# Repeated values by ScalarE and transposes, halved last steps, and a new issue order in a four-layer kernel

## Chip, cores and metric

The kernel runs on all 8 cores of one Trainium2 chip; each core computes 2 of the 16 batch elements, and the cores don't talk to each other. The metric is the device time in microseconds of the slowest core. Engines are named as in the profile: PE (TensorE, matrix products), DVE (VectorE), ACT (ScalarE), POOL (GpSimd), SP (SyncE, which issues most transfers).

## What is computed

Four layers run one after the other on x (16, 128, 256), with ctx_2048 as the other input. Layers 0 to 2 are cross attentions: 32 query heads on 8 key heads with residual and layer norm; 16 heads of size 8 whose attention gives a mean and a standard deviation that scale a normed input; 16 heads of size 16 with a gated residual. Layer 3 is a recurrent block with 32 heads of size 8, on which the change mostly works:

```python
x5 = xn[:, :, None] + sx[:, :, None] * (maa_stack + xxx)      # five mixes: k, w, v, r, g
w = jnp.exp(-jnp.exp(time_decay + jnp.tanh(x5[:, :, 1] @ decay_w1) @ decay_w2))
r, k, v = ...                                                 # x5[3] @ Wr.T, x5[0] @ Wk.T, x5[2] @ Wv.T, per head
g = jax.nn.silu(x5[:, :, 4] @ Wg.T)
def step(s, rkvw):                                            # over the 128 tokens, s is 8 x 8 per head
    a = k_t[:, :, :, None] * v_t[:, :, None, :]
    out = jnp.einsum('bhk,bhkd->bhd', r_t, u * a + s)
    return (a + w_t[:, :, :, None] * s, out)
...
att = ((a4 - m) * jax.lax.rsqrt(var + EPS)).reshape(b, l, E) * gn_w + gn_b
x = x + att * g @ Wo.T
xn2 = _ln(x, ln2_w, ln2_b); sx2 = _token_shift(xn2, state[:, i0])
xk = xn2 + sx2 * ffn_maa_k; xr = xn2 + sx2 * ffn_maa_r
rr = jax.nn.sigmoid(xr @ ffn_Wr.T); kk = jnp.square(jax.nn.relu(xk @ ffn_Wk.T))
x = x + rr * (kk @ ffn_Wv.T)
```

## The kernel before

A core's two batch elements are two lanes, 0 and 1. Each lane owns four of the eight PSUM banks, its own buffers and its own semaphores. On each engine a lane's work is a sequence of steps (a Python generator that yields after each), and the string `ORDER[engine]` says, character by character, which lane issues its next step: `0`, `1`, or, on PE alone, `w`, a filler product into a free bank (L840) that keeps PE active while it would wait. Engines run their queues in order, so a step that waits holds everything behind it, the other lane's too. Everything is computed once per lane, with all 128 tokens (or 2 x 128 channels) on the partitions; there are no other loops over tiles than those over heads.

The places in layers 0 and 1 that matter: the residual of layer 0 on DVE with its statistics (L1294, L1201), the rsqrt on POOL (L1115), and the scaling (L1298, L1300); the eight maxima per lane of layer 1 over scores (DVE L1321, scores on PE L555); the exponentials (ACT L979, scores L572); the two sums of the input of layer 1 (ACT L971, L973).

Layer 3 keeps the state with channels on the partitions, (head, key index), and one column d of the state's value index at a time: a state column needs the value v[h, d] on all 8 partitions of head h. Before, the values are projected with channels on the partitions, copied by ACT (KV3, second half), and PE spreads them with two selection matrices per step (`values_of_two`, L758, four steps a lane, each 2 columns d, two banks in turn). DVE multiplies by the keys (L1444) and scans over time (L1448); POOL multiplies three of the four results by the receptance (L1156), DVE the last (L1467); PE sums over the key index and subtracts the mean over the head (L789). The bonus (the u term) is a product of receptance and key on DVE (L1453), its sum on PE (L782) and the product with the values on DVE (L1461, the step bon). Then ACT squares (L1062), PE gets the variance (L809), ACT takes the root behind a table load (L1065, L856), DVE inverts and spreads it (L1475, L1476, the step rb; the step att before it is L1472), PE turns it (L814), DVE multiplies (L1480), and PE projects (L805 for the shift term of the norm times the gate, L819 for the rest). DVE adds the residual (L1483, X4) and takes the statistics (L1201), POOL the rsqrt, and the second token shift follows (L1405, L1407). DVE forms the first input of the channel mix (L1489), POOL the second, the receptance's (L1164, L1166). The last products (all in the helper at L356) are hidden layer, receptance and output; ACT and DVE apply relu and square (L1073, L1075; L1492, L1494), ACT the tanh of the receptance (L1078), DVE forms the output (L1498, L1499), SP stores it, lane by lane.

Two of the lines that the steps rest on:

```python
last = mm(bank(1 + i % 2)[:, D * d:D * d + D], SEL[:, 2 * i + d, :], KV3[c][:, 1, :], start=True, stop=True)   # L758
tt(now[:, :, :, 1:T], vd[:, :, :, 0:T - 1], keys[:, None, :, 0:T - 1].broadcast_to([P, 2, NC, T - 1]), ALU.mult)  # L1444
```

## Time and profile before

| | |
|---|---|
| median of 3 runs | 164.8 us (164.6 to 165.32) |
| the profiled execution, its time | 164.76 us |
| its span, slowest core (cores 162.4 to 163.0) | 163.0 us |
| PE busy | 146.1 us (90%), 1263 instructions |
| DVE busy | 116.6 us (72%), 247 |
| ACT busy | 87.9 us (54%), 187 |
| POOL busy | 38.3 us (24%), 71 |
| granted TensorE clock | 1.00 on all cores |

The busy time of PE holds the fillers (28.5 us of it) and is modelled, since matmuls overlap; a stage is read by when the next instruction starts. An engine's queue is in order, so the idle time before an instruction, given in brackets with what ended it, is where the queue stood. Layers 0 to 2 end at about 107 us, the scans run from 121 to 144 us, and the second half of layer 3 takes the rest.

### The profile page before, as it was taken

The numbers are of one execution on the slowest core, as the hardware profiler recorded it, in microseconds if no ns is written. First come the engines' busy times: TensorE is split into PE (matmuls) and PEld (weight loads), VectorE is DVE, ScalarE is ACT, GpSimd is POOL, SyncE is SP. The second block draws the span as 40 slices with busy tenths as digits, with TensorE's granted clock in tenths as the row PEclk, the third lists the DMA queues.
The fourth block names the chain that finished last, engine by engine and source line by source line (L and its number), as shares of the span: only waits on it lengthen the run. The fifth ranks groups of instructions, "written<-read, shape, count | busy, mean of one in ns | idle before, by whom it ended". The sixth has DMA issues, their size and how long they took to land.

```text
span 163.0 us, 3187 instructions; the slowest of 8 cores (162.4 to 163.0 us)
## 1 busy us (share of the span) xinstructions
PE 146.1 (90%) x1263; PEld 94.5 (58%) x1263; DVE 116.6 (72%) x247; ACT 87.9 (54%) x187; POOL 38.3 (24%) x71
## 2 busy tenths in 40 slices
PE   6779888989999989899987969979999999988882
PEld 2456635646644454343534645548898889865571
DVE  5158999764799799950046987376769799987762
ACT  2429799986862356779995625622421705405220
POOL 8501010001000136710000000003444926302550
PEclk9999999999999999999999999999999999999999
DMA  4889999810000000000000000000000000000000
GB/s 151 163 246 239 127 271 296 263 75 2 4 0 0 0 4 0 2 4 0 0 4 0 0 4 0 0 4 4 0 0 0 4 0 0 0 0 4 0 32 32
DMA packets 3749, 7.89 MB, mean 48 GB/s; under 512 B 1075, under 2 KB 2323, under 8 KB 3350
## 3 DMA queue, kind: packets, MB, share of 16 engines
q1 hardware_dynamic: 3444, 7.64, 18.0%
q8 instruction: 10, 0.16, 0.4%
q10 hardware_dynamic: 290, 0.04, 0.1%
q14 instruction: 5, 0.04, 0.1%
HBM read 7.42 MB, written 0.26 MB: 47 GB/s over the span
## 4 chain that ended last, share of the span: by engine, by line
PE 44%; DVE 19%; issue 15%; ACT 11%; DMA 4%; POOL 4%; POOLq 1%; ACTq 0%; DVEq 0%
PE PB L356 9%; PE PB L840 4%; DMA IDH<-in_ident_h 4%; PE PB L572 4%; PE PB L579 4%; DVE NM L1235 3%; PE PB L729 3%; PE PB L380 2%; PE PB L385 2%; ACT PROB L979 2%; PE PB L758 2%; DVE PROB L1444 2%; ACT PROB L927 2%; POOL KT L1164 2%; PE PB L470 1%
## 5 line engine op out<-in xcount | busy, mean ns | idle before, releaser
L840 PE MATMUL PB<-OPEN 128*128 128x512 bf16 (+1 forms) x107 | 28.5, 354 | 1.4 <-DVE OPEN L1175 1.4
L1115 POOL TENSOR_TENSOR RSTD<-VE,NHALF 128x1 f32<-128x1 f32 x6 | 3.7, 609 | 77.0 <-DVE VE L1204 77.0
L979 ACT ACTIVATE PROB<-PB 128x512 f32<-128x512 f32 x32 | 17.2, 603 | 5.0 <-PE PB L572 4.9
L1321 DVE TENSOR_REDUCE NM<-PB 128x4 f32<-128x1024 f32 x16 | 18.6, 1218 | 0.0
L849 ACT ACTIVATE PB<-M 128x512 f32<-128x512 f32 (+1 forms) x18 | 14.0, 788 | 3.9 <-PE PB L392 2.8
L840 PEld LDWEIGHTS PB<-OPEN 128*128 128x128 bf16 x107 | 9.1, 101 | 9.9 <-issue 5.8
L849 ACT ACTIVATE OTT<-PB 128x512 f32<-128x512 f32 (+1 forms) x16 | 8.3, 517 | 8.7 <-PE PB L356 5.7
L356 PE MATMUL PB<-PROB,W 128*128 128x128 f32 (+2 forms) x88 | 12.1, 282 | 0.1
L380 PE MATMUL PB<-IDH,QN 128*128 128x128 f16 x96 | 7.1, 220 | 5.0 <-DVE QN L1210 2.5
L356 PEld LDWEIGHTS PB<-PROB,W 128*128 128x128 f32 (+2 forms) x88 | 10.4, 179 | 1.8 <-DVE PROB L1419 0.6
L1448 DVE TENSOR_TENSOR_SCAN PROB<-WS,PROB 128x512 f32<-128x512 f32 x8 | 10.5, 1308 | 0.3
L927 ACT ACTIVATE PROB<-PB 128x512 f32<-128x512 f32 x16 | 9.3, 598 | 2.0 <-PE PB L462 1.9
L1156 POOL TENSOR_TENSOR PROB<-PROB,OTT 128x512 f32<-128x512 f32 x6 | 8.8, 1480 | 6.6 <-DVE PROB L1448 6.6
L1235 DVE TENSOR_REDUCE NM<-PB 128x8 f32<-128x1024 f32 x8 | 9.5, 1218 | 0.2 <-PE PB L432 0.2
L380 PEld LDWEIGHTS PB<-IDH,QN 128*128 128x128 f16 x96 | 5.6, 98 | 6.9 <-DMA IDH<-in_ident_h 2.1
L572 PE MATMUL PB<-QT,KT 27*128 27x256 f16 x64 | 8.7, 273 | 0.7 <-ACT PROB L979 0.5
L579 PE MATMUL PB<-PROB,V 128*32 128x256 f32 x128 | 8.6, 385 | 0.5 <-ACT PROB L979 0.4
L1151 POOL TENSOR_TENSOR PROB<-PROB,XNT 128x256 f32<-128x256 f32 x8 | 6.8, 869 | 8.5 <-DVE PROB L1426 8.4
L856 ACT ACT_TABLE_LOAD x5 | 6.4, 1283 | 3.2 <-issue 3.1
L758 PE MATMUL PB<-OTT,SEL 128*128 128x256 f32 x32 | 7.9, 380 | 0.0
L789 PE MATMUL PB<-PROB,SEL 128*128 128x256 f32 x32 | 7.9, 379 | 0.0
L1343 DVE RECIPROCAL RS<-PB 128x32 f32<-128x32 f32 x2 | 0.7, 358 | 9.4 <-PE PB L385 9.4
(215 smaller groups left out, 306.3 us busy)
## 6 DMA issues: line engine op xcount, KB each, us to landing
W<-in_wall SPq DMA_DIRECT2D x1, 2272.0 KB
SEL<-in_sel SPq DMA_DIRECT2D x1, 1152.0 KB
W<-in_wall SPq DMA_DIRECT2D x1, 1024.0 KB, 12.7
XC<-in_xc_in SPq DMA_DIRECT2D x2, 256.0 KB, 8.0
FQ<-in_first_q SPq DMA_DIRECT2D x1, 384.0 KB, 4.0
FKV<-in_first_kv SPq DMA_DIRECT2D x1, 256.0 KB, 4.2
M<-in_masks SPq DMA_DIRECT2D x2, 128.0 KB, 6.2
CXT<-in_turned SPq DMA_DIRECT2D x1, 256.0 KB, 5.8
```

Of the source, the lines that this page charges most:

```text
L356: last = mm(dst, lhs[n], weights[n], start=(n == 0 and not biased), stop=(n == len(lhs) - 1 and bias is None))
L380: last = pe.transpose(dst[:, P * n:P * n + P], src[:, P * n:P * n + P], IDH[:, :])
L572: last = mm(bank(u % 2)[:, D * k:D * k + D], KT1[rows_, c, 4 * k + tt_, :], QT[rows_, c, tt_:8:4, :], start=True, stop=True)
L579: last = mm(PB[32 * jj:32 * jj + 32, 4 * c + 2 + tt_ // 2, D * (tt_ % 2):D * (tt_ % 2) + D], V1[:, c, H1 * half + 4 * tt_ + jj, :], PROB[: ...
L758: last = mm(bank(1 + i % 2)[:, D * d:D * d + D], SEL[:, 2 * i + d, :], KV3[c][:, 1, :], start=True, stop=True)
L840: mm(free, OPEN[:, 0:P], OPEN[:, 0:free.shape[-1]], start=True, stop=True)
L849: return act.activation(o, a, ACT.Copy, scale=scale)
L927: act.activation(PROB[:, c, u, :], bank(u % 2), ACT.Exp).then_inc(sem["exp_done0"], 1)
L979: act.activation(PROB[:, c, u % 8, :], bank(u % 2), ACT.Exp).then_inc(sem["exp_done1"], 1)
L1235: dve.tensor_reduce(NM[:, c, :].rearrange("p (k g) -> p g k", g=4)[:, g0:g0 + 2, 4 * half:4 * half + 4], pair(2 - 2 * (n % 2)).rearrange(" ...
L1321: dve.tensor_reduce(NM[:, c, 16 * a + 8 * p:16 * a + 8 * p + 8].rearrange("p (t u) -> p u t", u=4)[:, j0:j0 + 2, :], pair(2 * (n % 2)).rea ...
L1448: dve.tensor_tensor_scan(run, flat(WS[:, c]), run, 0.0, ALU.mult, ALU.add).then_inc(sem["sc3"], 1)
```

## The change

- Values: PE projects them with tokens on the partitions. ACT writes them from PSUM four times with each value repeated 8 times (VREP, 128 x 512, two columns d at a time), and once plain (VT). PE turns four 128 x 128 squares of VREP per step in place of the two selection products. VT is turned too (two squares), and ACT copies the result into KV3 for the bonus. The selection matrices for the values are gone from the input (SEL has 10 in place of 18).
- The output projection of layer 3 (L805, L819), the residual and its statistics, the last product (fv3) and the final two DVE operations are done in halves of 128 columns, the two halves of a product in two banks.
- Lane 1's second input of the channel mix is formed on DVE by two operations in place of POOL's three; lane 0's stays on POOL.
- The four order strings are new. In DVE's, among others: lane 1's residual of layer 0 stands before lane 0's seventh maximum of layer 1 (it stood behind it); lane 0's att and rb stand right behind lane 1's second scan (they stood behind and around its third); lane 0's product y stands before lane 1's last scan; lane 0's output stands behind lane 1's relu and square. In ACT's, the two sums of lane 1's input of layer 1 stand behind lane 0's tenth exponential (before: behind the fourth). In PE's, the output product of layer 0 of lane 1 stands before lane 0's seventh scores of layer 1, and lane 0's bonus sum stands behind lane 1's first spread values and receptance projection. There are 113 fillers in place of 107.

The diff, without the order strings, the tables of semaphores and the renumbering of SEL:

```diff
+        VREP = [[reuse(tile, c, 0, (2 * D,)) for tile in (QN0, KN0, QN2, KN2)] for c in range(B)]
         BON = [reuse(QN0, c, 0, (D,)) for c in range(B)]
+        VT = [reuse(KN1, c, 0, (D,)) for c in range(B)]
...
-                to_channels(bank(0)[:, 0:D], "v3", X5[c][:, MIX["v"]]).then_inc(sem["v3_p"], 1)
+                to_tokens(bank(0)[:, 0:D], "v3", X5[c][:, MIX["v"]]).then_inc(sem["v3_p"], 1)
...
                 def values_of_two(i):
 
-                    if i == 0:
-                        pe.wait_ge(sem["vch3"], at("vch3", 1))
+                    name, k = VREP3[i]
+                    pe.wait_ge(sem[name], at(name, k))
                     if i >= 2:
                         pe.wait_ge(sem["a3"], i - 1)
-                    for d in range(2):
-                        last = mm(bank(1 + i % 2)[:, D * d:D * d + D], SEL[:, 2 * i + d, :], KV3[c][:, 1, :], start=True, stop=True)
+                    for n in range(2 * NC):
+                        last = pe.transpose(bank(1 + i % 2)[:, P * n:P * n + T], VREP[c][i][:, P * n:P * n + P], ID[:, :])
                     last.then_inc(sem[VD3[i][0]], 1)
...
+                pe.wait_ge(sem["values3"], at("values3", 1))
+                turn_two(0, VT[c]).then_inc(sem["vt3_t"], 1)
+                yield
...
-                    mm(bank(2)[:, 0:D], GB[c][:, P * n:P * n + P], wcol("o3", n), start=(n == 0), stop=False)
+                    mm(bank(2)[:, 0:P], GB[c][:, P * n:P * n + P], wcol("o3", n, 0, P), start=(n == 0), stop=False)
...
+                for n in range(NC):
+                    mm(bank(0)[:, 0:P], GB[c][:, P * n:P * n + P], wcol("o3", n, P, D), start=(n == 0), stop=False)
+                yield
                 pe.wait_ge(sem["y3"], at("y3", 1))
-                for n in range(NC):
-                    last = mm(bank(2)[:, 0:D], YT[c][:, n, :], wcol("o3", n), start=False, stop=(n == NC - 1))
-                last.then_inc(sem["y3_o"], 1)
-                yield bank(0)
+                for half, k in enumerate((2, 0)):
+                    for n in range(NC):
+                        last = mm(bank(k)[:, 0:P], YT[c][:, n, :], wcol("o3", n, P * half, P * half + P), start=False, stop=(n == NC - 1))
+                    last.then_inc(sem["y3_o"], 1)
+                yield bank(3)
...
+                if c:
+                    pe.wait_ge(sem["xr3_last"], NC)
+                else:
+                    pe.wait_ge(sem["xr3"], at("xr3", 1))
                 to_tokens(bank(3)[:, D:2 * D], "fr3", XKR[c][:, 1]).then_inc(sem["ff1"], 1)
...
-                to_tokens(bank(0)[:, 0:D], "fv3", KK[c]).then_inc(sem["ff2"], 1)
+                for half in range(2):
+                    project(bank(half)[:, 0:P], [KK[c][:, n, :] for n in range(NC)],
+                            [wcol("fv3", n, P * half, P * half + P) for n in range(NC)]).then_inc(sem["ff2"], 1)
...
+                values = bank(0)[:, 0:D].rearrange("p (h d) -> p d h", d=S3)
+
+                def repeat_values(i):
+                    return copy(VREP[c][i].rearrange("p (d h k) -> p d h k", d=2, k=S3),
+                                values[:, 2 * i:2 * i + 2, :, None].broadcast_to([P, 2, H3, S3]))
+
                 act.wait_ge(sem["v3_p"], at("v3_p", 1))
-                copy(KV3[c][:, 1, :], bank(0)[:, 0:D]).then_inc(sem["vch3"], 1)
+                repeat_values(0).then_inc(sem["vrep3"], 1)
...
+                repeat_values(1).then_inc(sem["vrep3b"], 1)
+                yield
                 act.wait_ge(sem["r3_p"], at("r3_p", 1))
                 copy(R3[c], bank(3)[:, 0:D]).then_inc(sem["r3"], 1)
                 yield
+                repeat_values(2).then_inc(sem["vrep3c"], 1)
+                yield
+                repeat_values(3).then_inc(sem["vrep3c"], 1)
+                copy(VT[c], bank(0)[:, 0:D]).then_inc(sem["values3"], 1)
+                yield
                 act.wait_ge(sem["g3_p"], at("g3_p", 1))
                 act.activation(GT[c], bank(3)[:, D:2 * D], ACT.Tanh, scale=0.5).then_inc(sem["g3_sb"], 1)
+                yield
+                act.wait_ge(sem["vt3_t"], at("vt3_t", 1))
+                copy(KV3[c][:, 1, :], bank(0)[:, 0:D]).then_inc(sem["vch3"], 1)
...
                 rsqrt(RSTD[:, c, :], VE[:, c, :], "var3", "rstd3", 2)
                 yield
+                if c:
+                    return
...
-                dve.wait_ge(sem["y3_o"], at("y3_o", 1))
-                tt(X4[:, c, :], bank(2)[:, 0:D], X3[:, c, :], ALU.add).then_inc(sem["x4"], 1)
-                dve.wait_ge(sem["x4"], at("x4", 1))
-                yield from norm3(X4[:, c, :], 2)
+                for half, k in enumerate((2, 0)):
+                    part = X4[:, c, P * half:P * half + P]
+                    dve.wait_ge(sem["y3_o"], at("y3_o", half + 1))
+                    tt(part, bank(k)[:, 0:P], X3[:, c, P * half:P * half + P], ALU.add).then_inc(sem["x4"], 1)
+                    dve.wait_ge(sem["x4"], at("x4", half + 1))
+                    last = dve.bn_stats(STH[:, c, half, :], part)
+                then(last)
+                dve.memset(IDLE_DVE[:, 0:1], 0.0)
+                then(dve.bn_aggr(MV[:, c, :], STH[:, c, :, :]))
+                ts(VE[:, c, :], MV[:, c, 1:2], 1e-5, None, ALU.add).then_inc(sem["var3"], 1)
+                yield
+                dve.wait_ge(sem["rstd3"], 2)
+                ts(XH3[:, c, :], X4[:, c, :], MV[:, c, 0:1], RSTD[:, c, :], ALU.subtract, ALU.mult).then_inc(sem["xh3"], 1)
                 yield
                 shift(2, "ln2w", "ln2b", "sx4")
                 for n in range(NC):
                     stt(XKR[c][:, 0, n, :], SX[:, c, n, :], vec("fmk", n), XNT[:, c, n, 1:T + 1], ALU.mult, ALU.add).then_inc(sem["xkr3"], 1)
                 yield
+                if c:
+                    for n in range(NC):
+                        stt(XKR[c][:, 1, n, :], SX[:, c, n, :], vec("fmr", n), XNT[:, c, n, 1:T + 1], ALU.mult, ALU.add).then_inc(sem["xr3_last"], 1)
+                    yield
                 dve.wait_ge(sem["ff1"], at("ff1", 2))
                 ts(KK[c][:, 1, :], bank(1)[:, 0:P], 0.0, None, ALU.max).then_inc(sem["kk3b"], 1)
                 dve.wait_ge(sem["kk3b"], at("kk3b", 1))
                 tt(KK[c][:, 1, :], KK[c][:, 1, :], KK[c][:, 1, :], ALU.mult).then_inc(sem["kk3b"], 1)
                 yield
-                dve.wait_ge(sem["ff2"], at("ff2", 1))
                 dve.wait_ge(sem["tr3"], at("tr3", 1))
-                then(stt(TR[c], TR[c], 1.0, bank(0)[:, 0:D], ALU.add, ALU.mult))
-                stt(OUT[c], TR[c], 0.5, X4[:, c, :], ALU.mult, ALU.add).then_inc(sem["done"], 1)
+                for half in range(2):
+                    part = slice(P * half, P * half + P)
+                    dve.wait_ge(sem["ff2"], at("ff2", half + 1))
+                    then(stt(TR[c][:, part], TR[c][:, part], 1.0, bank(half)[:, 0:P], ALU.add, ALU.mult))
+                    last = stt(OUT[c][:, part], TR[c][:, part], 0.5, X4[:, c, part], ALU.mult, ALU.add)
+                last.then_inc(sem["done"], 1)
```

## Rows read from the trace of the kernel before

**Rows 1.** Busy us by stage: window, length, PE, PEld, DVE, ACT, POOL, clock, DMA.

```profile
119.00:130.00 11.00, 11.00 (x76) 9.95 (x75) 9.56 (x16) 3.91 (x12) 7.50 (x7) 1.00 0.01 1
130.00:144.00 14.00, 13.86 (x75) 11.99 (x73) 13.76 (x20) 4.37 (x12) 5.38 (x5) 1.00 0.00 0
...
152.00:163.00 11.00, 6.92 (x37) 4.95 (x35) 5.15 (x16) 2.35 (x7) 3.52 (x5) 1.00 0.07 24
```

**Rows 2.** DVE timeline, layers 0, 1: start, us, instruction, [idle before <-releaser].

```profile
54.34 0.42 DVE L1294 TENSOR_TENSOR XH<-PB,XC 128x256 f32<-128x256 f32 x1 [0.26 <-PE PB L356]
...
56.53 0.48 DVE L1300 SCALAR_TENSOR_TENSOR X<-XH,RSTD,BCR 128x256 f32<-128x256 f32 x1 [0.51 <-POOL RSTD L1115]
...
61.13 9.21 DVE L1321 TENSOR_REDUCE NM<-PB 128x4 f32<-128x1024 f32 x8
```

**Rows 3.** Timeline of ACT, layer 1, the block of exponentials.

```profile
72.30 6.32 ACT L979 ACTIVATE PROB<-PB 128x512 f32<-128x512 f32 x12
```

**Rows 4.** Timeline of PE: four transposes, then a selection step, each with its follower.

```profile
46.33 0.66 PE L385 MATMUL PB<-ID,OTT 128*128 128x128 f32 x4
46.82 0.27 PE L840 MATMUL PB<-OPEN 128*128 128x256 bf16 x1
...
120.03 1.03 PE L758 MATMUL PB<-OTT,SEL 128*128 128x256 f32 x4
120.89 1.05 PE L356 MATMUL PB<-PROB,W 128*128 128x128 f32 x8
```

**Rows 5.** Timeline of DVE, layer 3: mixes, products with keys, scans, bonus, residual.

```profile
119.41 0.69 DVE L1426 TENSOR_TENSOR PROB<-PB,SX 128x512 f32<-128x512 f32 x1 [2.34 <-PE PB L729]
...
124.89 0.59 DVE L1453 SCALAR_TENSOR_TENSOR RUK<-OTT,SMALL 128x128 f32<-128x128 f32 x2
...
129.75 0.42 DVE L1461 TENSOR_TENSOR QN<-OTT,PB 128x256 f32<-128x256 f32 x1 [0.79 <-PE PB L782]
...
132.94 1.23 DVE L1448 TENSOR_TENSOR_SCAN PROB<-WS,PROB 128x512 f32<-128x512 f32 x1
...
135.38 1.58 DVE L1448 TENSOR_TENSOR_SCAN PROB<-WS,PROB 128x512 f32<-128x512 f32 x1
...
136.89 1.60 DVE L1453 SCALAR_TENSOR_TENSOR RUK<-OTT,SMALL 128x128 f32<-128x128 f32 x2
...
145.56 0.42 DVE L1483 TENSOR_TENSOR X<-PB,X 128x256 f32<-128x256 f32 x1 [0.62 <-PE PB L819]
```

**Rows 6.** Timelines of ACT and POOL: passes of three sizes, table load, product.

```profile
59.26 1.01 ACT L849 ACTIVATE KT<-PB 128x1024 f16<-128x1024 f16 x1
...
104.83 0.60 ACT L849 ACTIVATE OTT<-PB 128x512 f32<-128x512 f32 x1 [1.11 <-PE PB L675]
...
135.88 0.38 ACT L1052 ACTIVATE V<-PB 128x256 f32<-128x256 f32 x1 [3.14 <-PE PB L356]
136.29 1.28 ACT L856 ACT_TABLE_LOAD   x1
...
137.04 1.29 POOL L1156 TENSOR_TENSOR PROB<-PROB,OTT 128x512 f32<-128x512 f32 x1 [1.16 <-DVE PROB L1448]
```

**Rows 7.** Timelines of DVE and PE, the tail of layer 3.

```profile
151.07 0.41 DVE L1483 TENSOR_TENSOR X<-PB,X 128x256 f32<-128x256 f32 x1
...
155.19 0.73 DVE L1489 SCALAR_TENSOR_TENSOR KT<-SX,SMALL,XNT 128x128 f32<-128x128 f32 x2
...
157.44 0.29 DVE L1492 TENSOR_SCALAR KN<-PB 128x128 f32<-128x128 f32 x1 [0.23 <-PE PB L356]
...
160.33 0.42 DVE L1499 SCALAR_TENSOR_TENSOR QN<-KN,X 128x256 f32<-128x256 f32 x1
...
157.84 1.13 PE L356 MATMUL PB<-W,KT 128*128 128x256 f32 x4 [0.45 <-POOL KT L1166]
```

**Rows 8.** The page's transfer slices (40 equal ones) and one transfer issue.

```profile
DMA  4889999810000000000000000000000000000000
...
SEL<-in_sel SPq DMA_DIRECT2D x1, 1152.0 KB
```

More of the change, by code:

```diff
@@ L88 @@
 ALONE = ("m0_in xc_in mx_in out_stored opened mask_set mask_odd m_split lo1k lo2k exp_scores0 exp_done0 pv_done0 "
-         "exp_scores1 exp_done1 pv_done1 exp_scores2 pv_done2 xh3 xh3_t xnt3 var3 rstd3 a3 sc3 dve pool").split()
+         "exp_scores1 exp_done1 pv_done1 exp_scores2 pv_done2 xh3 xh3_t xnt3 var3 rstd3 a3 sc3 xr3_last dve pool").split()
 PLACE = {name: 0 for name in ALONE}
@@ L97 @@
         _at += int(_n or 1)
+VREP3 = (("vrep3", 1), ("vrep3b", 1), ("vrep3c", 1), ("vrep3c", 2))
 VD3 = (("vd3", 1), ("vd3b", 1), ("vd3b", 2), ("vd3c", 1))
@@ L128, in build @@
         IDH = sb("IDH", [P, P], F16)
-        SEL = sb("SEL", [P, 2 * S3 + 2, P])
+        SEL = sb("SEL", [P, S3 + 2, P])
         HG = sb("HG", [P, B, NC, 2])
@@ L171, in build @@
         ST = sb("ST", [P, B, 6])
+        STH = sb("STH", [P, B, 2, 6])
         MV = sb("MV", [P, B, 2])
@@ L778, in sequence @@
                 yield
+                pe.wait_ge(sem["values3"], at("values3", 1))
+                turn_two(0, VT[c]).then_inc(sem["vt3_t"], 1)
+                yield
                 pe.wait_ge(sem["ruk3"], at("ruk3", 1))
                 pe.wait_ge(sem["gt3"], at("gt3", 1))
-                mm(bank(3)[:, 0:D], SEL[:, 2 * S3 + 1, :], flat(RUK[:, c]), start=True, stop=True).then_inc(sem["ruks3"], 1)
+                mm(bank(3)[:, 0:D], SEL[:, S3 + 1, :], flat(RUK[:, c]), start=True, stop=True).then_inc(sem["ruks3"], 1)
                 yield
@@ L788, in sums_of_two @@
                     for d in (2 * i, 2 * i + 1):
-                        last = mm(bank(0)[:, 0:D], SEL[:, S3 + d, :], flat(A3[c][:, d]), start=(d == 0), stop=(d == S3 - 1))
+                        last = mm(bank(0)[:, 0:D], SEL[:, d, :], flat(A3[c][:, d]), start=(d == 0), stop=(d == S3 - 1))
                     return last
+                pe.wait_ge(sem["vch3"], at("vch3", 1))
                 sums_of_two(0)
@@ L796, in sequence @@
                 pe.wait_ge(sem["bon3"], at("bon3", 1))
-                mm(bank(0)[:, 0:D], SEL[:, 2 * S3, :], BON[c], start=False, stop=False)
+                mm(bank(0)[:, 0:D], SEL[:, S3, :], BON[c], start=False, stop=False)
                 yield
@@ L808, in sequence @@
                 for n in range(NC):
-                    last = mm(bank(3)[:, 16 * n:16 * n + 16], SQ[c][:, P * n:P * n + P], SEL[:, 2 * S3 + 1, 0:P:S3], start=True, stop=True)
+                    last = mm(bank(3)[:, 16 * n:16 * n + 16], SQ[c][:, P * n:P * n + P], SEL[:, S3 + 1, 0:P:S3], start=True, stop=True)
                 last.then_inc(sem["gvar3"], 1)
@@ L1459, in sequence @@
                     if i == 2:
+                        dve.wait_ge(sem["vch3"], at("vch3", 1))
                         dve.wait_ge(sem["ruks3"], at("ruks3", 1))
@@ L1532 @@
     of = np.arange(P) % S3
-    pick = [same * (of == d)[:, None] for d in range(S3)]
     centred = [same * ((of == d)[None, :] - 1.0 / S3) for d in range(S3)]
-    sel = cat(pick + centred + [ident - same / S3, same], axis=1).astype(np.float32)
+    sel = cat(centred + [ident - same / S3, same], axis=1).astype(np.float32)
     mask0 = a["mask_Bx1xSxS2_ff0"].reshape(B_ALL, T, T)
```

9 lines of the change are left out of this document (4 added, 5 removed), and 6 rows, old and new, of the table SIGNALS.

## The prediction

> **What bounds the kernel now.** All 8 cores lie within 0.6 us of each other and the granted clock of TensorE is full everywhere (2.4 GHz, clock 1.00), so one core's trace will do. Its span is 163.0 us, the run 164.76 us (1.76 us lie around the span), the median of the runs 164.8; I sum against 164.8. I read the timeline of each engine first, because two lanes share every engine in a hand-written order, so that an engine's wait also holds the other lane. Then the busy time by stage: from 119 to 144 us VectorE (DVE) is busy 23.3 of 25 us and TensorE (PE) has hardly a gap, whereas from 152 on both are half idle: a chain of latencies [rows 1]. So layer 3 has two limits side by side up to about 145 us, and a tail of 18 us behind them.
>
> **Part 1, the order in layers 0 to 2.** Before, the residual of lane 1 in layer 0 waits 0.26 us for PE and its scaling 0.51 us for GpSimd's rsqrt (POOL); then lane 1's eight maxima run as one block of 9.21 us from 61.13 [rows 2]. The new DVE order puts one of lane 0's maxima (about 1.15 us, 9.21 / 8) between these two steps, and PE computes the product that they need ahead of the maxima's scores. The rsqrt is over before that maximum is, so both waits, 0.77 us, should go. What is late next is ACT: the exponentials of both lanes run as one block, 12 in 6.32 us from 72.30 [rows 3], and PE feeds them in its own order; ACT also gets the two sums of lane 1's input directly ahead of lane 0's last exponentials. I take 0.6 us of gain (bounds 0 and 0.8).
>
> **Part 2, the values.** Before, two state columns' values are spread over a head by two selection products: 4 passes of 256 columns, 0.86 us from one start to the next (120.03 to 120.89). Now ACT writes them repeated and PE turns four squares. The nearest row is four 128x128 turnings, 0.49 us (46.33 to 46.82) [rows 4]. Eight such steps save 8 x 0.37 = 2.96 us of PE; the new turning of the plain values, two squares a lane, gives back 2 x 0.25 us. PE has 2.5 us less to do. Half products of the output and of the last projection add nothing to PE: the same columns in two parts. The selection matrices are half a megabyte smaller; their transfer is the last of the load and the load ends before the tenth of 40 slices, at about 37 us, while their first use is at 120 us: nothing [rows 8].
>
> How much of 2.5 us arrives? DVE has to run the same instructions in this stage: from lane 1's first mix at 119.41 (after a wait of 2.34 us for PE that the new order doesn't shorten: every PE step ahead of that mix is still ahead of it) to 144.94, when it starts to wait for the residual, it idles 0.79 us in one place, before the bonus product [rows 5]. So PE's saving reaches the end only there, or where contention changes:
> - The bonus wait, 0.79 us. It ends with one PE product, in front of which the new order puts two more steps of lane 1 (0.49 and 0.9 us) and a turning (0.25), against four steps that are 0.37 cheaper: about even. I take 0.25 us of gain (0 to 0.79).
> - Contention with POOL. The two products of receptance and key take 0.59 us for lane 0 and 1.60 us for lane 1, where they lie beside a POOL product that runs from 137.04 to 138.33 [rows 5, 6]. That POOL product follows lane 1's second scan; the new order puts lane 0's normalisation (att, one PSUM operand, and rb) behind that scan and the two products later. I take 0.8 us of gain (0 to 1.0).
> - A wait that the change adds: rb of lane 0 needs the standard deviation from ACT, and it now stands ahead of lane 1's third scan on DVE's queue; all of lane 1's scans are queued behind it. From lane 1's first scan (132.94) DVE gets there in 135.38 + 1.58 - 132.94 = 4.02 us plus about 0.4 for att [rows 5]. The other way round: four turnings 0.5, gate product of eight passes 0.9, tanh 0.38, table load 1.28 and its dummy 0.2, square 0.4, variance product 0.4, root 0.3, and some 0.4 of hand-overs: 4.8 us [rows 4, 6]; the dummy, the root and the hand-overs are estimates from the half-size pass of ACT. Cost 0.35 us (0 to 1.0).
> Together 0.7 us earlier at the end of lane 1's last scan step (bounds: 1.0 later, 1.8 earlier).
>
> The Trainium skill bears on the second of these. Its page "SBUF — State Buffer" (section "Who interferes with whom") says that VectorE and GpSimd share one pair of ports, held for a whole instruction, and that a DVE instruction with two SBUF inputs meets a GpSimd instruction that reads SBUF. By it the 1.60 us are two SBUF inputs against POOL, att with one PSUM operand goes free, and the whole 1.0 us is saved; the sum would be 0.2 us better.
>
> The cost of the repeated copies on ACT: no row has ACT read PSUM in steps of 8 with each element written 8 times. Lower bound the half-size pass, 0.38 us; upper bound twice the elements, 1.01 us for 128x1024; nearest by elements written is 0.60 us for 128x512 [rows 6], which I take. Four of these, one further copy and the last one make about 3 us more ACT a lane. ACT is busy 8.3 of the 25 us [rows 1], which hides it: behind the repeats are queued lane 1's tanh for the decay, its exponentials and the gate, and each has some 2 us in hand.
>
> **Part 3, the tail.** T is the end of lane 1's last scan product, 144.94.
> - The 0.62 us wait of the residual of lane 0 goes, since its output product is now done before T [rows 5]. Only half of it comes through, because lane 1's square, variance, root, rb and turning run as a chain from T in any case: -0.3.
> - Halves of residual and statistics: DVE takes 0.41 us for 256 columns and 0.29 for 128 [rows 7], so two operations in halves cost 4 x 0.29 instead of 2 x 0.41: +0.3 a lane. DVE reaches lane 1's residual only after lane 0's shift, when both halves of the product are long there, so nothing is overlapped: +0.6 for the two lanes.
> - Second receptance input on DVE. Before: lane 1's first input is done at 155.19 + 0.73 = 155.92, PE waits for POOL's second and starts the receptance product at 157.84, and the last output operation ends at 160.33 + 0.42 = 160.75, 4.83 us after 155.92 [rows 7]. After: DVE's two products 0.73, hidden beside the hidden-layer product on PE (0.9, plus 0.1); relu and square 0.63; then, newly in front of it, the output of lane 0 in halves (1.2); then that of lane 1 (1.2): 1.0 + 0.63 + 2.4 = 4.05 us. PE alone would be ready at 3.45, so lane 0's output costs 0.6 here. Net -0.8.
> - The two stores now follow each other by 1.2 us instead of 3.5: +0.1 (0 to 0.3).
> Tail: -0.3 + 0.6 - 0.8 + 0.1 = -0.4 us (bounds +0.4 and -1.0).
>
> Sum: 164.8 - 0.6 - 0.7 - 0.4 = 163.1 us.
>
> **The rivals.**
> - TensorE was the limit: its 2.5 us come through whole in place of the 0.7. For it: PE is busy 24.9 of the 25 us. Against it: DVE's single wait of 0.79 us. 164.8 - 0.6 - 2.5 - 0.4 = 161.3 us. Chance 0.12.
> - The gains are swallowed: ACT and PE hold the exponentials in layer 1 where they were (0), contention moves to other instructions of DVE (0), rb costs its 0.35 and the bonus gains 0.25, the tail 0.2. 164.7 us, no change. For it: DVE has just as many instructions, four of them more by the halves. Chance 0.22.
> - Slower, by one mechanism: the repeated copies on ACT's queue. If one takes 1.5 us, the four of lane 0 hold the gate's tanh by some 2.2 us and DVE's third scan of lane 0 behind it, and the four of lane 1 hold the gate and table load ahead of rb by 1 us more: 163.1 + 3.2 = 166.3 us. It decides from about 1.25 us a copy, over the upper bound of the rows; at 1.0 us it costs some 0.4. Chance 0.06.
> - The clock falls: 16 matmul steps become turnings, and PE gets gaps. If a quarter of layer 3's PE work (6 us) ran at 1.2 GHz, it would take 6 us more, of which some 2 meet gaps: 163.1 + 4 = 167 us. Against it: clock 1.00 in every stage, also in the half idle tail [rows 1]. Chance 0.03. The Trainium skill speaks for it: "TensorE: Matmul & The Clock Gate", Part 4 on the transpose, says that the full clock does not engage for transposes. The trace doesn't agree so far: turnings here take 0.12 us apiece at clock 1.00 [rows 1, 4].
>
> **How the numbers follow.** My forecast 163.1 has 0.57. About 0.5%, 0.8 us, is what a measurement of this kernel can tell from no change: the line lies at 164.0. Most of the forecast's own spread (161.9 to 164.3, its bounds being unlikely all at one end) and the first rival lie on the faster side: 0.53 + 0.12 = 0.65. Same: the rest of the forecast and nearly all of the second rival, 0.25. Slower: the two slow rivals and a tail in which the halves cost more than the receptance input gains, 0.10. The range for 8 in 10 is 161.3 to 165.2: from the first rival to somewhat above the second.
>
> **What would show it.** Right: maxima of lane 1 start 0.5 to 0.8 us earlier; values steps at 0.49 us; the repeats at 0.5 to 0.6 us; TensorE with gaps of 2 us in all between 119 and 144, DVE with a wait at rb of lane 0; receptance products of lane 1 at 0.6 us; the last output operation kept waiting by lane 0's output, not by PE. Wrong: lane 1's first mix well before 119 less part 1's gain (then PE was the limit), repeats over 1 us, or a granted clock below 1.00.

## The result and the profile after

The changed kernel takes 163.28 us (median of three runs, 163.19 to 163.39) against 164.84 us: ratio 0.9896, 95% interval 0.9866 to 0.9926, so 1.6 to 1.7 us less. A fourth run of 166.98 us, in which one core had a granted clock of 0.979, is a slow one and left out. The forecast was 163.1 us. The profiled execution took 163.19 us, with a span of 161.4 us on core 3 (before: core 3, 163.0). The sum held; its parts did not, and most of the runs below are about that. In the two profiles the parts of the prediction give -0.25 (part 1), -0.25 (part 2) and -1.1 us (part 3) where -0.6, -0.7 and -0.4 stood, so that the sum came out this close is luck.

The page after: PE has as much to do as before, DVE and ACT a little more (117.8 and 92.6 us against 116.6 and 87.9), POOL less. In the busy times by stage (window, length, then PE, PEld, DVE, ACT, POOL, clock, DMA) the changed layer 3 shows: PE has 1.4 us of gaps between 119 and 144 where it had 0.14 [rows 1], ACT 4.4 us more work, and DVE 0.3 us more.

```profile
PE 146.2 (91%) x1289; PEld 94.4 (58%) x1289; DVE 117.8 (73%) x257; ACT 92.6 (57%) x197; POOL 35.0 (22%) x68
```

```profile
119.00:130.00 11.00, 11.00 (x87) 9.90 (x86) 10.49 (x16) 6.69 (x20) 6.58 (x7) 1.00 0.01 1
130.00:144.00 14.00, 12.61 (x77) 10.67 (x76) 13.15 (x21) 6.00 (x16) 5.29 (x4) 1.00 0.00 1
152.00:161.00 9.00, 5.52 (x35) 4.36 (x35) 5.19 (x18) 1.80 (x5) 0.38 (x1) 0.98 0.09 29
```

DVE's timeline after, for the places of [rows 2], [rows 5] and [rows 7] (start, us, instruction, idle time before it and its releaser):

```profile
13.03 2.37 DVE L1270 TENSOR_REDUCE NM<-PB 128x8 f32<-128x1024 f32 x2
...
53.09 0.42 DVE L1329 TENSOR_TENSOR XH<-PB,XC 128x256 f32<-128x256 f32 x1
...
55.94 0.48 DVE L1335 SCALAR_TENSOR_TENSOR X<-XH,RSTD,BCR 128x256 f32<-128x256 f32 x1
...
60.71 2.35 DVE L1356 TENSOR_REDUCE NM<-PB 128x4 f32<-128x1024 f32 x2
63.25 6.88 DVE L1356 TENSOR_REDUCE NM<-PB 128x4 f32<-128x1024 f32 x6 [0.20 <-PE PB L559]
...
119.16 0.69 DVE L1461 TENSOR_TENSOR PROB<-PB,SX 128x512 f32<-128x512 f32 x1 [2.49 <-PE PB L733]
...
126.49 0.42 DVE L1492 SCALAR_TENSOR_TENSOR V<-V,PB 128x256 f32<-128x256 f32 x1 [0.18 <-ACT V L1082]
...
127.55 2.29 DVE L1483 TENSOR_TENSOR_SCAN PROB<-WS,PROB 128x512 f32<-128x512 f32 x1
129.76 0.39 DVE L1497 TENSOR_TENSOR QN<-OTT,PB 128x256 f32<-128x256 f32 x1
...
136.83 0.39 DVE L1508 TENSOR_TENSOR KT<-PB,V 128x256 f32<-128x256 f32 x1
137.82 0.35 DVE L1511 RECIPROCAL G<-G 128x32 f32<-128x32 f32 x1 [0.60 <-ACT G L1098]
138.21 0.29 DVE L1512 COPY KT<-G 128x256 f32<-128x256 f32 x1
138.42 0.61 DVE L1488 SCALAR_TENSOR_TENSOR RUK<-OTT,SMALL 128x128 f32<-128x128 f32 x2
...
143.75 0.69 DVE L1503 TENSOR_TENSOR PROB<-PROB,OTT 128x512 f32<-128x512 f32 x1
144.36 0.28 DVE L1521 TENSOR_TENSOR X<-PB,X 128x128 f32<-128x128 f32 x1
...
150.17 0.28 DVE L1521 TENSOR_TENSOR X<-PB,X 128x128 f32<-128x128 f32 x1
...
154.38 0.61 DVE L1534 SCALAR_TENSOR_TENSOR KT<-SX,SMALL,XNT 128x128 f32<-128x128 f32 x2
154.91 0.61 DVE L1538 SCALAR_TENSOR_TENSOR KT<-SX,SMALL,XNT 128x128 f32<-128x128 f32 x2
156.25 0.29 DVE L1541 TENSOR_SCALAR KN<-PB 128x128 f32<-128x128 f32 x1 [0.72 <-PE PB L360]
...
158.67 0.29 DVE L1550 SCALAR_TENSOR_TENSOR QN<-KN,X 128x128 f32<-128x128 f32 x1
```

What to see: the waits of lane 1's residual and scaling are gone, and lane 1's maxima start 0.42 us earlier (0.32 if both are counted from the first maximum of their trace, 13.13 before and 13.03 here), with a new break of 0.20 us. Lane 0's bonus product no longer waits 0.79 us, but the scan ahead of it takes 2.29 us in place of 1.22. The two products of receptance and key of lane 1 fall from 1.60 to 0.61 us, and rb of lane 0 waits 0.60 us for ACT. The residual of lane 0 follows the last scan product (143.75 + 0.69 = 144.44) at once, and the last output operation ends at 158.67 + 0.29 = 158.96 in place of 160.75.

PE, ACT and POOL after, for [rows 4], [rows 6] and the tail:

```profile
119.78 0.60 PE L762 MATMUL PB<-ID,QN 128*128 128x128 f32 x4
120.22 1.06 PE L360 MATMUL PB<-PROB,W 128*128 128x128 f32 x8
...
142.62 1.05 PE L831 MATMUL PB<-W,V 128*128 128x128 f32 x8
143.72 1.90 PE L796 MATMUL PB<-PROB,SEL 128*128 128x256 f32 x8
...
155.05 1.16 PE L360 MATMUL PB<-KT,W 128*128 128x128 f32 x8 [0.62 <-DVE KT L1534]
156.05 1.03 PE L360 MATMUL PB<-W,KT 128*128 128x256 f32 x4
157.01 1.13 PE L360 MATMUL PB<-W,KN 128*128 128x128 f32 x8
```

```profile
117.44 0.58 ACT L866 ACTIVATE QN<-PB 128x512 f32<-128x512 f32 x1
...
126.00 0.38 ACT L1082 ACTIVATE V<-PB 128x256 f32<-128x256 f32 x1 [2.91 <-PE PB L360]
...
145.66 0.38 ACT L1095 ACTIVATE PROB<-PB 128x256 f32<-128x256 f32 x1 [4.90 <-PE PB L796]
```

```profile
126.24 2.51 POOL L1189 TENSOR_TENSOR PROB<-PROB,OTT 128x512 f32<-128x512 f32 x2
```

A values step is now 0.44 us (119.78 to 120.22), a repeated copy on ACT 0.58. Lane 0's output product (142.62) is done before lane 1's last sums (143.72).

**Two stretches as a measure.** Lane 0's first maximum of layer 0 starts up to 1.5 us sooner on one core than on another, which blurs whole spans. From there on all eight cores of a profiled execution agree within 0.1 us. So I use two stretches of DVE's timeline beside the times: A, from the start of that first maximum (13.03 above) to the start of lane 1's first mix (119.16), and B, from there to the end of the last output operation. The table gives one value for each kernel; in A and in B, each core lies within 0.06 us of it.

| kernel | ratio to before (95%) | A, us | B, us |
|---|---|---|---|
| before | 1 | 106.28 | 41.34 |
| changed | 0.9896 (0.9866 to 0.9926) | 106.13 | 39.80 |
| before + early order | 0.9958 (0.9938 to 0.9978) | 105.98 | 41.35 |
| before + values | 0.9980 (0.9970 to 0.9991) | 106.26 | 41.27 |
| before + input on DVE | 0.9955 (0.9939 to 0.9972) | 106.28 | 40.82 |
| changed, values by selection | 0.9999 (0.9989 to 1.0009) | 106.15 | 41.53 |
| changed, input on POOL | 0.9922 (0.9907 to 0.9936) | 106.12 | 40.43 |
| changed, y of lane 0 late | 0.9992 (0.9980 to 1.0005) | 106.12 | 41.28 |
| changed, lane 0's receptance late | 0.9965 (0.9950 to 0.9979) | 106.12 | 40.94 |
| changed, variance later | 0.9930 (0.9912 to 0.9949) | 106.11 | 40.04 |
| changed, no POOL products | 0.9861 (0.9846 to 0.9875) | 106.11 | 39.34 |
| changed, whole residual | 0.9878 (0.9863 to 0.9893) | 106.12 | 39.72 |
| the same + lane 0's output whole and early | 0.9869 (0.9848 to 0.9890) | 106.12 | 39.69 |
| whole residual + decay product later | 0.9881 (0.9861 to 0.9900) | 105.95 | 39.71 |

### The profile page after: what moved, and what is told of

Same layout as the page of the kernel before. It is cut to its first block, busy times and chain, and to the rows that moved or that the text cites. A ratio compares the mean times of both kernels' runs of the same rounds, so it can differ in the third digit from the quotient of the medians.

```text
span 161.4 us, 3267 instructions; the slowest of 8 cores (160.2 to 161.4 us)
## 1 busy us (share of the span) xinstructions
PE 146.2 (91%) x1289; PEld 94.4 (58%) x1289; DVE 117.8 (73%) x257; ACT 92.6 (57%) x197; POOL 35.0 (22%) x68
## 4 chain that ended last, share of the span: by engine, by line
PE 57%; DVE 26%; ACT 9%; issue 5%; POOL 2%; DVEq 0%
PE PB L360 15%; PE PB L857 8%; PE PB L583 4%; PE PB L576 4%; PE PB L384 4%; DVE NM L1270 4%; PE PB L733 3%; DVE NM L1356 3%; PE PB L389 2%; DVE PROB L1483 2%; DVE PROB L1479 2%; PE PB L355 2%; PE PB L559 2%; ACT L873 2%; PE PB L679 2%
## 5 line engine op out<-in xcount | busy, mean ns | idle before, releaser
L857 PE MATMUL PB<-OPEN 128*128 128x512 bf16 (+1 forms) x113 | 31.5, 356 | 1.5 <-DVE ONES L1211 1.5
L857 PEld LDWEIGHTS PB<-OPEN 128*128 128x128 bf16 x113 | 9.9, 100 | 11.9 <-issue 8.1
L1483 DVE TENSOR_TENSOR_SCAN PROB<-WS,PROB 128x512 f32<-128x512 f32 x8 | 11.5, 1440 | 0.3
L866 ACT ACTIVATE QN<-PB 128x512 f16<-128x512 f32 (+1 forms) x10 | 5.9, 593 | 7.9 <-PE PB L363 3.9
L360 PE MATMUL PB<-PROB,W 128*128 128x128 f32 (+2 forms) x72 | 10.3, 282 | 0.1
L1189 POOL TENSOR_TENSOR PROB<-PROB,OTT 128x512 f32<-128x512 f32 x6 | 7.9, 1322 | 8.4 <-DVE PROB L1483 8.4
L360 PEld LDWEIGHTS PB<-PROB,W 128*128 128x128 f32 (+2 forms) x72 | 8.4, 176 | 1.5 <-DVE PROB L1454 0.6
L866 ACT ACTIVATE KN<-PB 128x512 f16<-128x512 f32 (+2 forms) x12 | 6.5, 563 | 3.4 <-PE PB L360 3.1
```

What stands on the lines that cost most here:

```text
L360: last = mm(dst, lhs[n], weights[n], start=(n == 0 and not biased), stop=(n == len(lhs) - 1 and bias is None))
L857: mm(free, OPEN[:, 0:P], OPEN[:, 0:free.shape[-1]], start=True, stop=True)
L866: return act.activation(o, a, ACT.Copy, scale=scale)
L1483: dve.tensor_tensor_scan(run, flat(WS[:, c]), run, 0.0, ALU.mult, ALU.add).then_inc(sem["sc3"], 1)
```

## The experiments

### Parts put alone into the kernel before

**The early order.** All four order strings of the change up to the end of layer 2; everything from layer 3 on as before.

```diff
 dve, layers 0 and 1 (step/lane; one of the moves)
-maximum 6/0  residual/1  scaling/1
+residual/1  maximum 6/0  scaling/1
```

> The kernel before with the new order of layers 0 to 2 alone; everything from layer 3 on as before. The account that the two traces give: lane 1's waits for its residual and its scaling go, everything behind is earlier by about 0.4 us, and nothing in layer 3 gives it back: 0.4 us less than before, 164.4 us (my forecast had 0.6 for this term, 164.2). Rival: layer 3's own waits swallow it, since lane 1's first mix came only 0.25 us earlier in the changed kernel: 0 to 0.2 us, 164.7 us.

164.3 us against 164.92, 0.7 us less by the ratio (0.36 to 1.02). In the stretches: A falls by 0.30 and B stays, so layer 3 swallows nothing. Another 0.1 us lies ahead of A, where the new string has no filler between lane 0's first two turnings: they start 0.99 us apart (9.18 and 10.17 on the slowest core), before 1.10 (9.00 and 10.10). So the trace shows 0.4 us; my forecast of 0.6 lies within the interval of the times and above the trace. The two waits that go make 0.77 us, but the new order opens a longer one in layer 0, at a copy of the queries that PE has to turn first. Counted from the first maximum that copy starts 0.36 us later (32.92 - 13.20 against 32.49 - 13.13); here, then before:

```profile
32.92 0.69 DVE L1254 COPY QT<-PB 128x1024 f16<-128x1024 f16 x1 [1.06 <-PE PB L380]
32.49 0.69 DVE L1254 COPY QT<-PB 128x1024 f16<-128x1024 f16 x1 [0.73 <-PE PB L380]
```

In the changed kernel A falls by 0.15 only; the last run says why.

**The values alone.** Repeated copies, turnings, plain turning; the new steps put into before's strings where they are needed.

```diff
-for d in range(2):
-    last = mm(bank(1 + i % 2)[:, D * d:D * d + D], SEL[:, 2 * i + d, :], KV3[c][:, 1, :], ...)
+for n in range(2 * NC):
+    last = pe.transpose(bank(1 + i % 2)[:, P * n:P * n + T], VREP[c][i][:, P * n:P * n + P], ID[:, :])
```

> The kernel before with the values part alone (ACT repeats, PE turns, one more turning of the plain values, smaller selection tile); order otherwise as before, the new steps put in right where they are needed; tail as before. What is disputed: putting the selection back into the changed kernel cost 1.5 us. Theory: PE's spare time is worth that only because the new order leans on it; in the old order only the wait of the bonus product (0.79 us) can go, and as in the changed kernel a scan beside POOL takes part of it back: 0.3 us less than before (0 to 0.5), 164.5 us. Rival: the values part is worth its 1.5 us in any order: 163.4 us. Rival on the other side: ACT's repeats stand ahead of the gate and of lane 1's decay and cost more than PE gains: 165.3 us or more.

164.67 us, 0.33 us less by the ratio (0.15 to 0.5): the size of the theory. The stretches show less, A 0.02 and B 0.07; where the difference lies is open. Both rivals, 1.5 us and a loss, are out. DVE's timeline shows why so little arrives: the bonus product's wait is down from 0.79 to 0.18 us, and the scan behind it is up from 1.53 to 2.16.

```profile
129.00 0.42 DVE L1485 TENSOR_TENSOR QN<-OTT,PB 128x256 f32<-128x256 f32 x1 [0.18 <-PE PB L788]
129.34 0.68 DVE L1467 TENSOR_TENSOR PROB<-PB,OTT 128x508 f32<-128x508 f32 x1
130.05 2.16 DVE L1471 TENSOR_TENSOR_SCAN PROB<-WS,PROB 128x512 f32<-128x512 f32 x1
```

**The receptance input of lane 1 on DVE alone.**

```diff
 # DVE, lane 1 only; POOL's step for it is taken out
+for n in range(NC):
+    stt(XKR[c][:, 1, n, :], SX[:, c, n, :], vec("fmr", n), XNT[:, c, n, 1:T + 1], ALU.mult, ALU.add)
```

> The kernel before with lane 1's second receptance input on DVE in place of POOL, and nothing else. By the trace of before DVE waits 0.41 us for the value product of lane 0 there, so two products of 0.6 us push lane 0's output by 0.2 us; the receptance product can start right behind the hidden product, at about 157.3 in place of 157.84, and lane 1's output follows it: 0.5 us less, 164.3 us. My forecast had 0.8 for this term. Rival: as little as the 0.3 us that undoing it in the changed kernel cost: 164.5 us; and none, 164.8 us, if the relu and square behind lane 0's output set the end.

164.37 us, 0.74 us less by the ratio (0.46 to 1.0), B 0.52 less; the theory had 0.5. PE's rows show the receptance product directly behind the hidden one, but also the hidden product behind lane 0's value product (155.46), 0.54 us after its input is there (156.00 on DVE):

```profile
155.46 1.03 PE L356 MATMUL PB<-W,KN 128*128 128x256 f32 x4
156.54 1.05 PE L356 MATMUL PB<-KT,W 128*128 128x128 f32 x8
157.43 1.03 PE L356 MATMUL PB<-W,KT 128*128 128x256 f32 x4
158.40 1.10 PE L356 MATMUL PB<-W,KN 128*128 128x256 f32 x4
```

In the kernel before, the hidden product started 0.42 us after its input (155.92):

```profile
156.34 1.05 PE L356 MATMUL PB<-KT,W 128*128 128x128 f32 x8
```

### Parts of the change undone

**Values by selection again,** all else, the new order too, as changed: the edit of the values above in reverse, and the steps for the repeats and the plain turning empty.

> The changed kernel with the values part undone: values projected with channels on the partitions and spread by PE's two selection products per step (0.86 us in place of about 0.44); ACT's repeated copies, the plain copy and PE's turning of it are gone; order, halves and receptance input as changed. My account: DVE is the limit of the scan stage, so 2.5 us more PE work cost 0 to 0.6 us: 163.3 to 163.9 us, and DVE's waits for PE between the first mix of lane 1 and its last scan product add up to under 1 us more. Rival, PE is the limit there: 165.8 us.

164.87 us: all of the gain is lost (B 1.73 longer), far over the 0 to 0.6 of my account and under the rival's 2.5. With selection steps of 0.86 us (127.37 to 128.24) PE is late: lane 0's bonus sum stands behind lane 1's first values step and receptance projection in the new order, and starts at 130.89, 11.47 us after lane 1's first mix (119.42), in place of 9.67 (128.83 - 119.16). DVE waits 1.25 us for it, and 1.41 us for the gate's tanh, whose projection is late on PE too.

```profile
129.13 1.03 PE L762 MATMUL PB<-OTT,SEL 128*128 128x256 f32 x4
130.00 1.05 PE L360 MATMUL PB<-PROB,W 128*128 128x128 f32 x8
130.89 0.60 PE L787 MATMUL PB<-RUK,SEL 128*128 128x256 f32 x2
```

Values and order are worth what they are together: the values in the old order bring 0.07 us of B (0.33 by the times), and the new order without the cheap values, with all the other parts of the change, brings no gain at all (0.9999).

**The receptance input of lane 1 on POOL again.**

```diff
-if c:
-    pe.wait_ge(sem["xr3_last"], NC)
-else:
-    pe.wait_ge(sem["xr3"], at("xr3", 1))
+pe.wait_ge(sem["xr3"], at("xr3", 1))
```

> The changed kernel (163.3 us) with one part undone: lane 1's second receptance input is formed by POOL again, as before; DVE's two operations are left out of its queue, all else as changed. My account: the receptance product waits for POOL (2.1 us after the shift instead of DVE's 0.6 behind the first input), starts some 0.8 us later, and the last output operation ends 0.5 to 0.8 us later: 163.8 to 164.1 us. Rival: DVE's queue, not PE, sets the end (lane 0's output stands ahead of lane 1's), so POOL's time is hidden and DVE is rid of 0.6 us: 163.3 us or down to 162.7.

163.64 us, 0.4 us over the changed kernel by the medians and by the ratios; B is 0.63 longer, within the 0.5 to 0.8 of my account; the times lie a little under it. Lane 1's output waits 0.43 us for PE where it waited for nothing, because PE waits for POOL:

```profile
156.71 1.13 PE L360 MATMUL PB<-W,KT 128*128 128x256 f32 x4 [0.44 <-POOL KT L1196]
```

**y of lane 0 behind lane 1's last scan** (DVE's string).

```diff
 dve (step/lane)
-y/0  scan 3/1
+scan 3/1  y/0
```

> The changed kernel with one DVE step moved: y of lane 0 (normalised sums times gate) from ahead of lane 1's last scan to behind it, where the kernel before had it. Theory: the tail's largest gain that my forecast didn't list is that lane 0's output product on PE, which waits for y, no longer stands in the middle of lane 1's last sums. With y late the product starts at about 144.5 in place of 142.6, and lane 1's sums, some 1.9 us, queue behind it: square, variance and residual of lane 1 come 1.2 to 1.6 us later, 164.5 to 164.9 us. Rival (my forecast's view): a chain from lane 1's last scan sets the tail in any case, and only the residual's wait of 0.62 us comes back, half of it at the end: 163.6 us.

164.73 us, B 1.48 longer: the theory. Lane 0's output product waits for y, and lane 1's sums stand behind it; the last sums end 1.5 us later after the first mix than in the changed kernel.

```profile
144.18 1.16 PE L831 MATMUL PB<-W,V 128*128 128x128 f32 x8 [1.23 <-DVE V L1516]
145.39 1.89 PE L796 MATMUL PB<-PROB,SEL 128*128 128x256 f32 x8
```

The kernel before lost less by its late y, since PE had one of the two last sums ahead of the output product there: its square began 1.48 us after the last scan product (146.42 - 144.94), the changed kernel's 1.22 us after (145.66 - 144.44).

**The receptance product of lane 0 behind lane 1's second turning** (PE's string).

```diff
 pe (step/lane)
-receptance/0  turning/1
+turning/1  receptance/0
```

> The changed kernel with lane 0's receptance product on PE put back behind lane 1's second turning, and its tanh on ACT behind lane 1's scaling, as in the kernel before. Theory: lane 0's receptance and value products then stand one behind the other ahead of lane 1's hidden product, which starts 0.5 us after its input in place of at once (156.54 against 156.00 with the old tail and the receptance input on DVE, 155.05 against 154.99 in the changed kernel): 0.4 to 0.5 us more from lane 1's first mix to the end, 163.8 us. Rival: DVE sets the end by lane 0's output, which is in the way with either order: 163.3 us, no change.

164.29 us, B 1.14 longer: more than either said, and for another reason. The kernel did not do what the expectation says: the places that I moved in ACT's string were empty ones of lane 0, so its tanh still stood ahead of lane 1's scaling. The tanh waited for the late product, the scaling behind it, and DVE for that:

```profile
155.31 0.43 DVE L1442 TENSOR_TENSOR SX<-XNT 128x256 f32<-128x256 f32 x1 [1.29 <-ACT XNT L1038]
```

So the run doesn't price the hidden product's place on PE; it shows what one step moved on one queue costs when the step that reads it stays on another. That lane 0's receptance early is worth 0.3 to 0.5 us stays an inference from the rows (155.05 and 156.54 above).

**The variance later:** two more half products, used by nobody, ahead of each lane's variance product.

```diff
 for n in range(NC):
     mm(bank(2)[:, 0:P], GB[c][:, P * n:P * n + P], wcol("o3", n, 0, P), start=(n == 0), stop=False)
+for n in range(NC):
+    mm(bank(1)[:, 0:P], GB[c][:, P * n:P * n + P], wcol("o3", n, P, D), start=True, stop=True)
```

> The changed kernel with two more half products of the gate (results used by nobody) on PE between the half gate product and the variance product of each lane, so that the variance comes as late as behind a whole gate product. Theory: variance, root, rb, y and residual of lane 1 hang on it directly: 0.4 us more, 163.7 us. Rival: the chain is covered by DVE's work for lane 0 (its normalisation and second shift lie between): less than 0.15 us, 163.4 us.

163.71 us, 0.4 us more by the medians and 0.56 by the ratios, B 0.24 more. PE spends 0.44 us on them, but in the changed kernel the variance product has to wait for ACT's square anyway, and it starts only 0.26 us later after the last scan product (1.92 us in place of 1.66). So the half gate product ahead of the variance is worth about 0.24.

**POOL's products cut to one column,** which leaves that part of the computation out.

```diff
-tt(A3[c][:, 2 * i:2 * i + 2]..., R3[c][:, None, :].broadcast_to([P, 2, D]), ALU.mult)
+tt(A3[c][:, 2 * i, 0, 0:1], A3[c][:, 2 * i, 0, 0:1], R3[c][:, 0:1], ALU.mult)
```

> The changed kernel with POOL's six products of state columns and receptance cut to one column of one partition row each (their numbers are left out of the result, the signals stay). My account: these products hold up DVE where they lie beside operations with two inputs in SBUF: one scan takes 2.29 us and two 1.50 and 1.58 in place of 1.22, so the end of lane 1's last scan product moves from 144.4 to some 142.7 and the time to 161.6 us. Rival, PE or the chain through ACT sets the stage: under 0.5 us, 162.9 us or more.

162.59 us, 0.6 to 0.7 less by the times, B 0.46 less; far from 1.7 and close to the rival's limit of 0.5. All scans take 1.22 to 1.26 us, but the wait of the bonus product is back:

```profile
127.78 1.22 DVE L1482 TENSOR_TENSOR_SCAN PROB<-WS,PROB 128x512 f32<-128x512 f32 x1
129.76 0.42 DVE L1496 TENSOR_TENSOR QN<-OTT,PB 128x256 f32<-128x256 f32 x1 [0.76 <-PE PB L789]
```

So the 1.07 us by which that scan is longer in the changed kernel are mostly time in which the bonus product would have waited for PE.

### Versions

**The residual and its statistics whole,** the output product in halves (the halves swap their banks).

```diff
-for half, k in enumerate((2, 0)):
-    tt(part, bank(k)[:, 0:P], X3[:, c, P * half:P * half + P], ALU.add)
-    last = dve.bn_stats(STH[:, c, half, :], part)
+tt(X4[:, c, :].rearrange("p (h x) -> p h x", h=2), PB[:, 4 * c:4 * c + 3:2, 0:P], X3..., ALU.add)
+then(dve.bn_stats(ST[:, c, :], X4[:, c, :]))
```

> The changed kernel with the residual and its statistics whole again on DVE (one addition of 256 columns that reads both banks, one statistics operation) while the projection stays in halves. My account: the halves only cost, since DVE comes to both residuals when both halves of the product are there: each lane 0.3 us less on DVE, the end 0.3 to 0.5 us earlier, 162.9 us. Rival: the halves overlap with the projection and pay; whole operations then make it 0.2 to 0.4 us slower, 163.6 us.

162.95 us against 163.28; the intervals of the ratios overlap, and B is 0.08 less. So the halves gain nothing and cost little; what DVE saves, it then waits for ACT's square (0.43 us in place of 0.15).

**The same, and lane 0's output whole, ahead of lane 1's relu and square.**

> The changed kernel with three things undone: residual and statistics whole (measured at 0.4 us less), the output of lane 0 whole, and that output put back ahead of lane 1's relu and square. DVE waits 0.72 us for PE at that place in the changed kernel, and the whole output takes about as much, so it should fit into the wait. Theory: then the end hangs on PE (hidden, receptance and value products of lane 1 in a row), which stands only 0.1 us behind DVE: 0.5 us less than the changed kernel, 162.85 us. Rival: DVE is the only limit of the tail, and the whole 1.1 us of lane 0's output come off the end: 161.9 us. Rival: the relu and square come later and the value product with them: 163.1 us.

163.0 us, 0.3 us under the changed kernel by the medians; B 0.11 under it and 0.03 under the last: less than the 0.5 of the theory, but by its mechanism. Lane 0's output fits into DVE's wait, and lane 1's now waits for PE:

```profile
156.38 0.29 DVE L1538 TENSOR_SCALAR KN<-PB 128x128 f32<-128x128 f32 x1
156.71 0.29 DVE L1540 TENSOR_TENSOR KN<-KN 128x128 f32<-128x128 f32 x1
157.93 0.29 DVE L1553 SCALAR_TENSOR_TENSOR KN<-KN,PB 128x128 f32<-128x128 f32 x1 [0.94 <-PE PB L360]
```

DVE and PE set the end within 0.1 us of each other.

**Whole residual, and lane 0's decay product on PE behind lane 1's first product of layer 3.**

> The changed kernel with residual and statistics whole again, and lane 0's decay product on PE put back behind lane 1's first product of layer 3. Theory: in the traces the time from the first turning to lane 1's first mix is 0.15 us longer in the changed kernel than in the kernel before with the new early order alone, since that decay product (0.58 us) stands ahead of lane 1's products; this comes back, and the whole residual gives 0.1 to 0.4: 0.25 to 0.5 us less than the changed kernel, 162.8 to 163.0 us. Rival: lane 0's exponentials come later, so does its first scan, and DVE gets to the same point at the same time: as with the whole residual alone, 163.0 us.

162.7 to 163.1 us. A is 0.17 less than in the changed kernel, B 0.09: 0.26 us, the lower end of the theory. The times don't separate it from the whole residual alone (162.95). These three versions are ahead of the kernel before by 1.2 to 1.3% and, in the stretches, ahead of the changed kernel by 0.08 to 0.26 us.

## Why the prediction was right in its sum and wrong in most of its parts

- **Part 1, order of layers 0 to 2 (forecast -0.6): right way, size too large by the trace.** Alone -0.7 by the times (-0.36 to -1.02), -0.4 in the trace; in the changed kernel's trace -0.25. The two waits went as named. But lane 1's maxima start only 0.32 us earlier, counted from the first maximum, where I named 0.5 to 0.8: I had left 0.2 us of the two waits for what is late next and looked for it at ACT; the new order opens 0.36 us at the query copy of layer 0. Not foreseen either: in layer 3 the new order puts lane 0's decay product ahead of lane 1's first products, and 0.17 us of this is lost there (A; the last run gets it back). I had looked only at which PE steps stand ahead of lane 1's first mix, not at their order among each other; that step was wrong.
- **Part 2, the values stage (forecast -0.7): the size failed.** From lane 1's first mix to the end of its last scan product the time fell from 25.53 to 25.28 us: -0.25. The term that failed is contention, -0.8: the two products fell from 1.60 to 0.61 us as forecast, but a scan that ran 1.22 us now takes 2.29. The bonus wait went whole (-0.79 where I had -0.25), rb of lane 0 waits 0.60 us (forecast 0.35), and a wait of 0.18 us for the gate's tanh is new. Without POOL's products the bonus wait is back at 0.76, so the two terms can't be added: what the scan loses is mostly what the bonus product would have waited.
- **"PE's saving reaches the end only at DVE's wait, 0.79 us": right for the order before, wrong for the new one.** In before's order the values bring 0.07 us of B (0.33 by the times); taken out of the changed kernel they cost 1.73. I priced the values against the waits of before, whereas the new order had already spent the time that they free. The rival of PE as the limit fell by its size, 161.3 us, and the rival of no change by the interval of the ratio.
- **Part 3, the tail (forecast -0.4): direction right, size failed.** From the end of the last scan product to that of the last output it fell from 15.81 to 14.52 us, -1.29; the store gave back 0.19 (the span ends 2.44 us after the output, before 2.25; forecast 0.1). The step that failed lies between T and the end of lane 1's first input of the channel mix: it was forecast 0.3 longer (-0.3 for the wait, +0.6 for the halves) and is 0.43 shorter (10.55 us in place of 10.98). Term by term:
  - The residual's wait, -0.3 "because the chain from T runs in any case": the chain itself got shorter. The square starts 0.26 us sooner after T, the variance product 0.49, and lane 1's residual 0.40 (150.17 - 144.44 against 151.07 - 144.94). The early y and the half gate product do this; neither stood in my sum.
  - Halves, +0.6: 0.08 us by the stretch, 0.3 by the medians (residual and statistics; the last output in halves was not undone for both lanes). I took DVE as the limit there, but ACT's square and POOL's rsqrt covered most of it.
  - Receptance input, -0.8: the stretch it was worked out on, from the end of lane 1's first input (154.38 + 0.61 = 154.99) to the end of the last output operation, fell from 4.83 to 3.97 us (forecast 4.05). But the input alone gives 0.52 and costs 0.63 when undone, so this agreement is in part luck too. Lane 0's output was in front of lane 1's as forecast, but PE stood only 0.1 us behind it.
  - Missing: lane 1's hidden product no longer queues behind lane 0's value product (0.42 us after its input before, 0.06 now), which is about the rest of that stretch's gain. Read from the rows, not isolated by a run.
- **ACT's repeats: right in price and in being hidden.** 0.58 to 0.60 us (taken: 0.60). DVE's new wait of 0.18 us for the gate is not theirs: ACT stood idle 2.91 us for PE ahead of that tanh (126.00), since PE comes to the gate's projection later in the new order. The run with the same copies in the old order has no such wait. The slower rival, 1.5 us a copy, is out.
- **The clock.** The granted clock is 1.00 between 119 and 144 us, with the eight values steps now turnings at 0.11 us apiece, and 0.98 in the tail of this core. The Trainium skill, "TensorE: Matmul & The Clock Gate", Part 4, says that the full clock does not engage for transposes; in this trace, where the turnings stand among matrix products, the clock stays full, so it doesn't agree for such a mix.
- **Which operands meet.** By the Trainium skill, "SBUF — State Buffer", section "Who interferes with whom", an operation with two SBUF inputs meets POOL and one with a PSUM operand goes free. The trace agrees on both: the scan beside POOL took 2.29 us, att with a PSUM operand 0.39. That contention can come back at another instruction is what I had left out of my sum.

## What to carry to other kernels

Price a saving and a new order together: a cheaper step on a full engine can be worth nothing in the old order and be what the new order stands on, and only both crossings (each part alone in the old kernel, each undone in the new) show it. A blocked instruction in front of one that would wait anyway costs little, and one that is freed may only move the overlap: look at what else the other engine will then meet. In a tail of latencies follow each engine's queue for the product that one lane puts in front of the other; moving a step means moving its reader on the next queue too.

## What the runs showed of the hardware

- Where a scan on DVE and a product on POOL, both with two SBUF inputs, met, the one that started first kept its time and the other was held. In the changed kernel POOL's second product started 0.08 us ahead of the scan (127.47 and 127.55): it took its 1.28 us, and the scan 2.29 in place of 1.22. In the kernel before the scan started 0.08 us ahead of the product (127.73 and 127.81): the scan took 1.22 us, and the product 2.21. So a small shift in the order of two starts decides which engine loses 1 us. POOL's product after, then before:

```profile
127.47 1.28 POOL L1189 TENSOR_TENSOR PROB<-PROB,OTT 128x512 f32<-128x512 f32 x1
127.81 2.21 POOL L1156 TENSOR_TENSOR PROB<-PROB,OTT 128x512 f32<-128x512 f32 x1
```

- From lane 0's first maximum on, the eight cores of the changed kernel's profile repeat 146 us of work to within 0.06 us; their spans differ by 1.2 us (160.2 to 161.4), and the first maximum itself starts between 11.99 and 13.03 us.
